# Two gate ends of a graph layer taken chunk by chunk, with the query sums in PSUM

## The edit

- The query sums lie in the free end of PSUM bank 7 and no longer in SBUF (`small_g`).
- The last group's shift is cut in two: chunks 0 to 4 ahead of the last unit's sum (`early`), chunk 5 after it (`done`). Tanh and the subtraction of the input are cut in the same way.
- The alpha product of the first three tiles takes chunks 0 to 4 of all three tiles after `early`, and chunk 5 after `done`.
- The blend of chunks 0 to 2 is a stage ahead of the last three tiles' drains; the blend of each of chunks 3 to 5 comes after the next tile's drain. Each chunk has a mark of its own.
- The first relation of the second convolution runs chunk by chunk over its four tiles (two panels x two token halves) and waits for each chunk alone. The turn to tokens after the second gate takes the first feature half of both token tiles first, chunk by chunk as well.

```diff
-                if i == last and g == 0:
-                    wait_all(pe, self.last_after)
+                if i == last and g == 0 and self.last_chunks:
+                    yield from self.chunk_by_chunk(pe, w, x, tiles)
+                    continue
...
+    def chunk_by_chunk(self, pe, w, x, tiles):
+
+        early, final = self.last_chunks
+        pe.wait_ge(*early.at)
+        for o, tile in enumerate(tiles):
+            for c in range(KC - 1):
+                pe.matmul(tile.ps[:, 0:self.cols], w[:, c, o * P:(o + 1) * P], x[:, c, :], start=False, stop=False)
+            yield self.chunk * (KC - 1) / KC
+        pe.wait_ge(*final.at)
+        c = KC - 1
+        for o, tile in enumerate(tiles):
+            pe.matmul(tile.ps[:, 0:self.cols], w[:, c, o * P:(o + 1) * P], x[:, c, :], start=False,
+                      stop=True).then_inc(*tile.filled.by)
+            yield self.chunk / KC
...
+    def chunk_by_chunk(self, pe):
+
+        x = self.inputs[0][1]
+        for c, ready in enumerate(self.chunks):
+            pe.wait_ge(*ready.at)
+            for tiles, panels, _ in self.groups:
+                w = weights(pe, panels[0])
+                for t, tile in enumerate(tiles):
+                    if c == 0:
+                        fill(pe, tile)
+                    mm = pe.matmul(tile.ps[:, 0:COLS], x[:, c, t * P:(t + 1) * P], w[:, c, :], start=(c == 0),
+                                   stop=(c == KC - 1))
+                    if c == KC - 1:
+                        mm.then_inc(*tile.filled.by)
+            yield 4 * 4 * COLS / 2400
...
     def t(self, pe):
         wait_all(pe, self.after)
+        if self.chunks:
+            yield from self.chunk_by_chunk(pe)
+            return
...
     def t(self, pe):
-        wait_all(pe, self.after)
         for i, tile in enumerate(self.tiles):
-            t, half = divmod(i, 2)
+            half, t = divmod(i, 2)
             fill(pe, tile)
             for c in range(3):
+                pe.wait_ge(*self.after[3 * half + c].at)
                 mm = pe.transpose(tile.ps[:, c * P:(c + 1) * P], self.xT[:, 3 * half + c, t * P:(t + 1) * P],
                                   self.k.ident)
             mm.then_inc(*tile.filled.by)
...
+        self.early = lane.mark("V")
         self.summed.append(lane.mark("V"))
-        self.shifted.append(lane.mark("V"))
+        self.done = lane.mark("V")
...
-            *self.shifted[b].by)
+    def shift(self, dve, b, a, z, mark):
+
+        x = self.out[:, a:z, b * NB:(b + 1) * NB]
+        dve.wait_ge(*self.summed[b * KC + z - 1].at)
+        dve.tensor_tensor(x, x, self.query_sums[:, a:z, b:b + 1].to_broadcast([P, z - a, NB]), ALU.add).then_inc(
+            *mark.by)
 
     def v(self, dve):
         self.copy_queries(dve, 0)
@@ -1160,63 +1195,93 @@
             if i >= 1:
                 self.sum_up(dve, i - 1)
             if i > KC and i % KC == 1:
-                self.shift(dve, b - 1)
+                self.shift(dve, b - 1, 0, KC, self.shifted[b - 1])
             yield self.unit_time
+        self.shift(dve, B - 1, 0, KC - 1, self.early)
         self.sum_up(dve, len(self.UNITS) - 1)
-        self.shift(dve, B - 1)
+        self.shift(dve, B - 1, KC - 1, KC, self.done)
 
 
 class GateTanh(Stage):
 
     time = 0.5
 
-    def __init__(self, lane, q, h, out, after=()):
+    def __init__(self, lane, q, h, out, after):
         super().__init__(lane)
...
-        self.tanh = lane.mark("A")
-        self.done = lane.mark("V")
+        self.cuts = [slice(0, (KC - 1) * N), slice((KC - 1) * N, KC * N)]
+        self.tanh = [lane.mark("A") for _ in self.cuts]
+        done = [lane.mark("V") for _ in self.cuts]
+        self.ready = [done[c // (KC - 1)] for c in range(KC)]
 
     def a(self, act):
-        wait_all(act, self.after)
-        act.activation(self.out, self.q, ACT.Tanh).then_inc(*self.tanh.by)
+        for cut, after, mark in zip(self.cuts, self.after, self.tanh):
+            act.wait_ge(*after.at)
+            act.activation(self.out[:, cut], self.q[:, cut], ACT.Tanh).then_inc(*mark.by)
         yield self.time
 
     def v(self, dve):
-        dve.wait_ge(*self.tanh.at)
-        dve.tensor_tensor(self.out, self.out, self.h, ALU.subtract).then_inc(*self.done.by)
+        for cut, tanh, c in zip(self.cuts, self.tanh, (0, KC - 1)):
+            dve.wait_ge(*tanh.at)
+            dve.tensor_tensor(self.out[:, cut], self.out[:, cut], self.h[:, cut], ALU.subtract).then_inc(
+                *self.ready[c].by)
         yield self.time
 
 
+def mix(dve, lane, change, x, h, c, done):
+
+    dve.wait_ge(*change.ready[c].at)
+    lane.step("V", dve, dve.tensor_tensor(x[:, c, :], x[:, c, :], change.out[:, c * N:(c + 1) * N], ALU.mult))
+    dve.tensor_tensor(x[:, c, :], x[:, c, :], h[:, c, :], ALU.add).then_inc(*done.by)
+
+
 class GateMix(Stage):
 
-    time = 2.0
-
-    def __init__(self, lane, k, alpha, rest, change, h, out):
-        super().__init__(lane)
-        self.k, self.change, self.h, self.out = k, change, h, out
-        self.ready = [tile.drained for tiles, _, _ in alpha.groups for tile in tiles]
-        self.summed = [tile.drained for tiles, _, _ in rest.groups for tile in tiles]
-        self.late = [lane.mark("A") for _ in self.summed]
-        self.ready += self.late
-        self.done = lane.mark("V")
+    time = 0.5
+
+    def __init__(self, lane, alpha, change, h, out):
+        super().__init__(lane)
+        self.alpha = [tile.drained for tiles, _, _ in alpha.groups for tile in tiles]
+        self.change, self.h, self.out = change, h, out
+        self.mixed = [lane.mark("V") for _ in self.alpha]
+
+    def v(self, dve):
+        for c, (alpha, mixed) in enumerate(zip(self.alpha, self.mixed)):
+            dve.wait_ge(*alpha.at)
+            mix(dve, self.lane, self.change, self.out, self.h, c, mixed)
+        yield self.time
+
+
+class MixRest(LinearFeatures):
+
+    def __init__(self, lane, k, inputs, partial, partial_ready, change, h, out):
+        super().__init__(lane, k, inputs, 3, None, "V")
+        self.k, self.partial, self.partial_ready = k, partial, partial_ready
+        self.change, self.h, self.out = change, h, out
+        self.alpha = [lane.mark("A") for _ in range(3)]
+        self.mixed = [lane.mark("V") for _ in range(3)]
+
+    def v(self, dve):
+        wait_all(dve, self.partial_ready)
+        for o, tile in enumerate(self.groups[0][0]):
+            yield self.chunk
+            dve.wait_ge(*tile.filled.at)
+            dve.tensor_tensor(self.out[:, 3 + o, :], tile.ps[:, 0:N], self.partial[:, o, :], ALU.add).then_inc(
+                *tile.drained.by)
+            if o:
+                self.mix(dve, o - 1)
+        self.mix(dve, 2)
+
+    def mix(self, dve, o):
+        dve.wait_ge(*self.alpha[o].at)
+        mix(dve, self.lane, self.change, self.out, self.h, 3 + o, self.mixed[o])
 
...
     def a(self, act):
-        for i, (summed, late) in enumerate(zip(self.summed, self.late)):
...
-            act.wait_ge(*summed.at)
-            act.activation(self.out[:, c, :], self.out[:, c, :], ACT.Sigmoid,
-                           bias=self.k.col("bq", c)).then_inc(*late.by)
-        yield self.time
-
-    def v(self, dve):
-        dve.wait_ge(*self.change.done.at)
-        for c, ready in enumerate(self.ready):
-            dve.wait_ge(*ready.at)
-            x = self.out[:, c, :]
-            self.lane.step("V", dve, dve.tensor_tensor(x, x, self.change.out[:, c * N:(c + 1) * N], ALU.mult))
-            ins = dve.tensor_tensor(x, x, self.h[:, c, :], ALU.add)
-        ins.then_inc(*self.done.by)
-        yield self.time
+        for o, tile in enumerate(self.groups[0][0]):
+            yield self.chunk
+            act.wait_ge(*tile.drained.at)
+            x = self.out[:, 3 + o, :]
+            act.activation(x, x, ACT.Sigmoid, bias=self.k.col("bq", 3 + o)).then_inc(*self.alpha[o].by)
...
-        query_sums = small_g[:, 128:128 + KC * B].rearrange("p (c b) -> p c b", c=KC)
+        query_sums = banks[7][:, 2 * GateSum.QUERIES * L:2 * GateSum.QUERIES * L + KC * B].rearrange(
+            "p (c b) -> p c b", c=KC)
...
-        def relations(lane_, hT, panels_at, after):
+        def relations(lane_, hT, panels_at, after, chunks=None):
             for r in range(R):
                 sent = LinearTokens(lane_, k, [(PANELS[panels_at] + 2 * r, hT)], 2, copy_half(messages[r]),
-                                    after=after)
+                                    after=after if r == 0 else (), chunks=chunks if r == 0 else None)
             return sent
...
-            change = GateTanh(G, u(14), u(12), u(4), after=[gate.done])
+            change = GateTanh(G, u(14), u(12), u(4), [gate.early, gate.done])
             alpha = LinearFeatures(G, k, [(PANELS["alpha_w"], H1), (PANELS["alpha_w"] + 2, H3)], 3,
                                    act_col(k, H2, ACT.Sigmoid, "bq"), "A", drain_after=[gate.done],
-                                   last_after=[gate.done])
```

(42 more changed lines are left out.)

## What the kernel has to compute

```python
def _gate(h, q, Wg, bg, Wq, bq):          # h 256 x 768 in 8 groups, q 8 x 64 x 768
    h3 = h.reshape(B, N, F)
    hg = jnp.einsum('bnf,gf->bng', h3, Wg[:, :F])
    qg = jnp.einsum('blf,gf->blg', q, Wg[:, F:]) + bg
    attn = jax.nn.sigmoid(hg[:, :, None, :] + qg[:, None, :, :])
    qi = jnp.einsum('bnlf,blf->bnf', attn, q)
    alpha = jax.nn.sigmoid(jnp.einsum('bnf,gf->bng', h3, Wq[:, :F]) + jnp.einsum('bnf,gf->bng', qi, Wq[:, F:]) + bq)
    hn = alpha * jnp.tanh(qi) + (1.0 - alpha) * h3
    return hn.reshape(B * N, F)
...
h = jax.nn.relu(_rgcn(x, W_rel1, W_root1, b1, src, dst, edge_type))
h = _gate(h, query_embs, Wg, bg, Wq, bq)
h = jax.nn.relu(_rgcn(h, W_rel2, W_root2, b2, src, dst, edge_type))
h = _gate(h, query_embs, Wg, bg, Wq, bq)
```

## Baseline

| | |
|---|---|
| median of 3 runs | 1670.12 us (1666.9 to 1675.19) |
| the profiled execution | 1675.44 us, span 1673.7 us |
| busy over the span | PE 89%, PEld 66%, DVE 56%, POOL 36%, ACT 27% |
| mean granted clock of TensorE | 0.938 |
| chain that ended last | PE 48%, issue 24%, DVE 20%, POOL 4%, ACT 2% |
| PE busy, clock, in the first gate (184 to 368 us) | 155.01 us of 184, 0.88 |

### Profiler output for the unedited kernel

How to read it: one execution, slowest core, us unless ns; L and a number is a source line. 1 busy time by engine, 2 the same in 40 slices (tenths; PEclk the granted TensorE clock), 3 DMA queues, 4 the chain that set the end, 5 groups by cost and what they waited for, 6 DMA issues and landing times.

```text
span 1673.7 us, 17329 instructions
## 1 busy us (share of the span) xinstructions
PE 1493.9 (89%) x6765; PEld 1097.9 (66%) x6765; DVE 941.2 (56%) x1480; ACT 456.9 (27%) x852; POOL 598.9 (36%) x364
## 2 busy tenths in 40 slices
PE   6998976888999999899999888999999788768997
PEld 3576644665778766689966758555757657536774
DVE  5633979892029999362335641742357655784314
ACT  0003654541037655144300012400212120331113
POOL 0002967870028888079700035200007620000442
PEclk9999988799999999979999599999998898979899
DMA  4324312413344435163313043024333013101400
GB/s 177 143 102 150 104 66 48 166 70 113 121 143 151 132 104 223 71 250 136 146 44 151 1 164 124 6 85 158 144 136 137 29 42 145 73 38 40 189 0 20
DMA packets 30465, 181.75 MB, mean 109 GB/s; under 512 B 4640, under 2 KB 5152, under 8 KB 13736
## 3 DMA queue, kind: packets, MB, share of 16 engines
q1 hardware_dynamic: 30384, 180.64, 30.1%
HBM read 167.25 MB, written 0.79 MB: 100 GB/s over the span
## 4 chain that ended last, share of the span: by engine, by line
PE 48%; issue 24%; DVE 20%; POOL 4%; ACT 2%; DMA 1%; SPq 1%; DVEq 0%; ACTq 0%; POOLq 0%
PE bank L500 12%; PE bank L425 6%; DVE arena L1136 6%; PE bank L341 4%; PE bank L342 4%; PE bank L343 4%; DVE arena L1159 3%; PE bank L548 2%; PE bank L2746 2%; PE bank L1053 2%; POOL later_weight_low L295 2%; PE bank L1909 1%; DVE arena L1142 1%; PE bank L842 1%; PE bank L1706 1%
## 5 line engine op out<-in xcount | busy, mean ns | idle before, releaser
L500 PE MATMUL bank<-panel,arena 128*128 128x384 f32 x1296 | 443.7, 494 | 11.2 <-DVE arena L1217 5.3
L1118 POOL TENSOR_TENSOR arena<-arena 128x1536 f32<-128x1536 f32 (+1 forms) x96 | 321.7, 3371 | 249.6 <-ACT arena L1088 249.0
L500 PEld LDWEIGHTS bank<-panel,arena 128*128 128x128 f32 x1296 | 247.7, 193 | 169.7 <-issue 6.9
L425 PE MATMUL bank<-arena,panel 128*128 128x256 f32 x1116 | 268.2, 386 | 10.9 <-DVE arena L1142 4.2
L1088 ACT ACTIVATE arena<-bank 128x512 f32<-128x512 f32 x384 | 203.6, 602 | 156.4 <-DVE arena L1136 84.5
L425 PEld LDWEIGHTS bank<-arena,panel 128*128 128x128 f32 x1116 | 214.1, 194 | 47.3 <-issue 5.1
L1136 DVE TENSOR_REDUCE arena<-arena 128x32 f32<-128x2048 f32 x96 | 219.4, 2286 | 4.5 <-POOL arena L1118 1.3
L649 POOL TENSOR_TENSOR small_g<-small_g,exponents 128x2 f32<-128x2 f32 (+1 forms) x12 | 15.3, 1275 | 538.8 <-DVE small_g L705 538.7
L1053 PE MATMUL bank<-gate_pairs,gate_stack 128*128 128x512 f32 x384 | 160.3, 507 | 30.6 <-ACT arena L1088 22.6
L295 POOL TENSOR_TENSOR later_weight_low<-panel,later_weight_high 128x384 fp32r<-128x384 f32 x108 | 118.6, 1133 | 52.7 <-ACT later_weight_high L289 52.7
L1053 PEld LDWEIGHTS bank<-gate_pairs,gate_stack 128*128 128x128 f32 x384 | 75.5, 200 | 74.1 <-ACT arena L1088 29.3
(11 more groups left out here) (362 smaller groups left out, 2308.2 us busy)
## 6 DMA issues: line engine op xcount, KB each, us to landing
panel<-in_panels SPq DMA_DIRECT2D x128, 1152.0 KB, 6.9
row_pair<-in_rows SPq DMA_DIRECT2D x15, 384.0 KB, 8.9
row<-in_rows SPq DMA_DIRECT2D x12, 384.0 KB, 6.2
gate_stack<-query_high SPq DMA_DIRECT2D x32, 96.0 KB, 2.2
gate_stack<-query_low SPq DMA_DIRECT2D x32, 96.0 KB, 2.2
gate_stack<-node_high SPq DMA_DIRECT2D x16, 192.0 KB, 2.7
gate_stack<-node_low SPq DMA_DIRECT2D x16, 192.0 KB, 3.2
arena<-in_x SPq DMA_DIRECT2D x2, 768.0 KB, 4.6
```

What stands on the lines that cost most here:

```text
L425: mm = pe.matmul(ps, w[:, c, o * P:(o + 1) * P], x[:, c, :], start=start, stop=stop)
L500: mm = pe.matmul(ps, x[:, c, t * P:(t + 1) * P], w[:, c, :], start=start, stop=stop)
L1118: pool.tensor_tensor(z, z, q, ALU.mult).then_inc(*self.multiplied[i].by)
```

## On the chip

Change in run time: -1.7%.

| | before | after |
|---|---|---|
| median | 1672.62 us (4 runs) | 1645.11 us (4 runs, 1642.26 to 1646.01) |
| ratio | | 0.9828, 95% interval 0.9803 to 0.9852 |
| profiled execution, span | 1675.44, 1673.7 us | 1642.26, 1640.5 us |
| mean granted clock of TensorE | 0.938 | 0.947 |

The kernel became 27.5 us faster by the medians and 33.2 us by the two profiled executions; the profile of before is of one of its slower executions and that of after of the fastest.

The account below looks back on a forecast made before the run. VectorE was taken to bind the second gate, TensorE close behind; VectorE and GpSimd set both gates' pace. Gains of 4 + 6 + 3.6 + 5.2 + 4.3 = 23 us, less 1 to 2, gave 1648 us, range 1640 to 1658.

Parts of the forecast that it names:

- The shift waits for GpSimd in SBUF and not in PSUM: Both gates: the 1202 and 2774 ns shifts wait on the SBUF side VectorE shares with GpSimd; all would take 0.36 us.
- The first gate, counted at 4 us: First gate: seven shorter shifts free 5.9 us of VectorE, of which 4 us were counted as gain.
- The second gate, counted at 6 us: Second gate: seven shifts free 16.9 us of VectorE, but TensorE has about 8 us free; 6 us counted.
- The first gate's end, 3.6 + 5.2 = 8.8 us: First gate's end: five of six chunks starting early gain 3.6 us; the relation by chunks covers twelve blends, 5.2 us.
- The second gate's end, 4.3 us: Last drain to transposes: blends between drains and half the transposes run before gain 4.3 us; early chunks bring nothing.
- The feared cut of TensorE's clock in the second gate: Second gate: clock cut once idle gaps close; 12% less over 147 us costs about 18 us, ending at 1666 us.
- One to two us taken off for panels that come free later: First relation holds both its panels to its end, so panels come free later: a loss of 1 to 2 us.

## Looking back

### Why the prediction was right, and where a step was off

The prediction was 1648 us with a range of 1640 to 1658, the median 1645.11. The main cause of the outcome is twofold, and both halves are shown by themselves. With the query sums in PSUM, VectorE's shifts no longer wait for GpSimd's running multiply (0.34 us each and not up to 3.3), and with the blends between the drains and the relation by chunks TensorE's two stops at the first gate's end shrank from 4.22 and 5.28 us to 0.77 and none. With only the query sums moved to PSUM the kernel took 0.9913 of before, with only the gate ends changed and the sums left in SBUF 0.9908; the product, 0.9822, agrees within the intervals with 0.9828 for the whole change. Term by term:

- The shift waits for GpSimd in SBUF and not in PSUM: right. It had 1202 and 2774 ns on average in the two gates and has 342 ns in both. A shift that came at 543.30 us, in the middle of a GpSimd multiply from 542.47 to 545.66 us, ended at 545.88. All fourteen shifts that the kernel before ran beside a multiply ended 0.2 us behind that multiply's end. With the sums in PSUM a shift that came at 524.38 us, in the middle of a multiply from 523.56 to 526.75 us, took 0.34 us. The prediction read this as a wait on a side of SBUF that VectorE shares with GpSimd. The runs show that much of it: the place of one operand alone took the shifts of the second gate from a mean of 2777 ns (the sums back in SBUF) to 342, and GpSimd's multiplies wait for VectorE's splits in turn (3.80 and 3.89 us, and 3.21 and 3.19 without them). What in the chip the two wait for no run shows. By forms: shifts with both inputs in SBUF wait to the end of the running multiply, and the query splits did so too (3.92 and 4.17 us in the first gate before), save for one at 308.54 us in the kernel before. That one took 0.88 us inside a multiply of 5.42 us, where 3.5 are usual in that gate, so there the multiply seems to be what waited. The shift with one input in PSUM takes 0.36 us at most, and the reduction (one input) takes 2.27 to 2.29 us in all its 96 records of the kernel before, 38 of which lie wholly inside a multiply. But a multiplication of 128x2 by a number out of PSUM, with one tensor input in SBUF, took 3.39 us beside a multiply and 0.22 without one. So it is not two-input instructions alone that wait.
- The first gate, counted at 4 us: too small. Two profiles show 10.0 us. With the sums back in SBUF the gate took 203.4 us against 206.96 in the profile of before, with the same instructions in the same order, so 3.5 us of that are a difference between executions; from 203.4 down to 197 leaves 6 to 6.5 us. The first 25 of its 48 multiplies show it best: two profiles with the sums in SBUF agree there to 0.02 us, and with the sums in PSUM they are 6.0 us shorter. The term was the 5.9 us of the seven shifts cut to 4 with no row behind the cut, and it looked at the shifts alone: the query splits fell from 9.0 to 6.0 us as well, since they met GpSimd at another moment.
- The second gate, counted at 6 us: 7.9 us by the two profiles. It was 6.6 us with the sums moved alone, and as much with the whole change but the relation in one piece; the clock in this gate was 0.99 in these two and not 1.00. The size was right and the reason only half. The prediction took 16.9 us of VectorE as free and let TensorE's 8 us of idle time be the cap. In fact 17.1 us came free, but the query splits, also with both inputs in SBUF, went from 2.8 to 10.8 us, for in the faster gate they no longer fell into GpSimd's pauses. With these splits left out the gate took 161.8 us in place of 166.8, and only then was TensorE busy all the time (164.96 of 165 us).
- The first gate's end, 3.6 + 5.2 = 8.8 us: 8.5 us measured, from the last multiply to the first relation. The two idle times shrank by 3.45 and 5.28 us, nearly as said. That the sum agrees so well is in part luck: a new wait of 1.64 us for ScalarE came in, and TensorE's products between the two stops took 1.4 us less (20.70 to 19.28 us busy), since the half clock behind the first stop (0.50 from 370 to 373 us before, 1.00 from 357 to 378 us after) was gone. Who covers the blends was said wrong. The prediction gave all of 5.2 us to the relation by chunks; with the relation in one piece TensorE idled 2.1 us, so the blends between the drains bring 3.2 us of it.
- The second gate's end, 4.3 us, with the early chunks bringing nothing there: 4.6 us measured. From the last drain to the last transposes it was 5.25 us and is 2.07, and 8 of the 12 transposes run before those. How much the early chunks bring there was not measured by itself.
- The feared cut of TensorE's clock in the second gate did not come: the granted clock is 1.00 before and after. In the two other kernels with 6.6 us it was 0.99, and the gate was 1.3 us longer than after the change. No run shows a cut that comes as idle time closes: without the query splits TensorE was busy 164.96 of 165 us at a clock of 1.00. The 12% were an estimate: the first gate's clock was 0.88 before, and in the second gate no run was more than 0.01 below 1.00.
- One to two us taken off for panels that come free later: wrong in sign. From the first relation to the second gate 1.4 us were gained. TensorE waits for no panel there, and the three relations took 15.48 + 30.96 = 46.4 us where they had taken 48.2. The difference is the clock: behind the stop of 5.28 us TensorE ran at half clock at first, and without the stop it does not. Just behind it before, then all the way to the second gate after (length, busy times, clock):

```profile
394.00:397.00 3.00, 2.82 (x5) 1.61 (x6) 0.12 (x1) 0.00 (x0) 0.00 (x0) 0.50 0.00 0
```

```profile
377.00:473.00 96.00, 94.42 (x342) 64.44 (x341) 12.95 (x24) 6.38 (x12) 0.00 (x0) 1.00 0.40 135
```

Predicted 22 us, measured 27.5. What was missed is about 2 us in the first gate, 0.6 to 2 us in the second, and nearly 3 us at the relations (1 to 2 us taken off where 1.4 came in). The two profiles lie 33.2 us apart; of the rest of that, 3.5 us is the difference between executions in the first gate, and some 2 us came behind the second gate's end, in a part that no experiment looked at.

### What to carry to other kernels

Beside a GpSimd that works through long SBUF instructions, look at the spread of VectorE's short ones: here the same shape took 0.36 us at best and 3.3 at worst, it stood for GpSimd's current instruction, and this was booked as busy time. Bringing one of the two operands into PSUM (here 48 columns at the end of a bank that was already there) took the wait away with no work moved (2774 to 342 ns for a shift of the second gate). Look at every instruction of the loop that can wait like this, also the small ones of other branches, as what is freed for one can be lost by the next that now meets GpSimd at a worse moment (here 17.1 us were freed in the second gate and 8.0 of them lost to the splits). At a stage's end, first put the element-wise work between the drains of the product that feeds it, and only then cut the consumer by chunks: here the first brought 3.2 us and the second 2.1.

### What the runs showed of the hardware that was not expected

After the same stop of TensorE of about 6 us the next products ran at different speeds from one execution to the other: six records took 4.04 us in the kernel before and 2.61 in the changed one with the sums back in SBUF, whose instructions stand in the same order there; at full clock they take 2.10. Over 262 to 310 us the mean granted clock was 0.78 in both. Just behind the stop it was 0.50 in both and then 1.00, but not for equally long: in the kernel before the half clock lasted to about 267.5 us, 5.9 us from the first product behind the stop, and all six records took 0.84 to 0.85 us each; in the other it lasted to about 266.3 us, 2.9 us from the first product, and only the first of the six took 0.84 us, the second 0.68 and the other four 0.49. What sets the moment of the rise no run shows.

The first gate was 3.5 us longer in the one than in the other, and the clock alone does not make that: over the gate it was 0.89 in both. The slower products made 1.4 us. Behind them the instructions met GpSimd at other moments, and one of 0.22 us took 3.39 ahead of a stop of TensorE of 6.05 us. This is read from the two timelines; no run varied it alone. So a difference of 3 us between two single profiles of this kernel need not come from the change. Where the distances between the same instructions begin to differ is the place to look: up to there two profiles agree to 0.02 us.

GpSimd is held up by VectorE as well. Its multiplies that came while a query split was running took 3.80 and 3.89 us; with the splits left out the same two took 3.21 and 3.19.
